# Linear attention inside a four-layer kernel: three of six channel convolutions move from VectorE to GpSimd, with plain evictions ahead of them and one buffer of low blocks

## What was changed

ScalarE copies the raw projections of jobs 3 to 5 from PSUM to one of two buffers. GpSimd then multiplies a job by its four taps in one operation (128 x 1,024 elements), adds the pairs of products that stand one token apart (128 x 512), and adds the two sums two tokens apart (128 x 256) into the channel tile; two zero columns ahead of each product stand for the padding. On GpSimd's list the three jobs come before the keys and queries of the same batch. VectorE keeps jobs 0 to 2, and batch 0 keeps the old way for all six. The waits of TensorE for a free PSUM bank now end with the raw copy for jobs 3 to 5. The low blocks have one buffer. The seven places that passed `conv_step` counts to TensorE's waits and a third `zeroed` count are changed alike and left out below.

```diff
@@ -825,13 +825,14 @@
 
 LOADS, GATE_LOADS, LATE_LOADS = 10, 4, 4
 CONVS = len(JOBS) * (TAPS - 1)
+POOL_FROM, TAPS_STEPS = 3, TAPS - 1
 EARLY_BATCHES = 2 * GROUP_BATCHES
 EARLY_ROWS = EARLY_BATCHES * HALVES
 LAST_ROWS = 3 * GROUP_TILES
 
 
 PER_BATCH = {
-    "tap_ready": len(JOBS), "job_ready": len(JOBS), "conv_step": (TAPS - 1) * len(JOBS), "silu_done": len(JOBS),
+    "tap_ready": len(JOBS), "job_ready": len(JOBS), "conv_step": (TAPS - 1) * POOL_FROM, "pool_step": TAPS_STEPS * (len(JOBS) - POOL_FROM), "silu_done": len(JOBS),
     "square_ready": QK_JOBS, "a_spread": 16 * (1 + DH),
     "norms_ready": QK_JOBS, "ln_ready": QK_JOBS, "rnorm_ready": QK_JOBS, "kq_pool": 2, "kq_vector": 2, "kqg_ready": 2,
     "e_ready": DH, "beta_ready": 2, "scores_ready": DH, "aq_ready": DH, "even_folded": 1, "folded": 2, "inv_step": 2 * (SUB - 1),
@@ -1058,15 +1059,59 @@
 class Channels:
 
 
-    def __init__(self, nc, S, ps, banks, win, taps, chan, square, xnT):
-
-        self.nc, self.S, self.ps, self.banks = nc, S, ps, banks
+    def __init__(self, nc, S, ps, banks, win, taps, chan, square, xnT, raw=None, scaled=None):
+
+        self.nc, self.S, self.ps, self.banks, self.raw, self.scaled = nc, S, ps, banks, raw, scaled
         self.win, self.taps, self.chan, self.square, self.xnT = win, taps, chan, square, xnT
 
     def place(self, j):
 
         col = (j % 2) * SEQ
         return self.ps[0:JOBS[j][1], self.banks[j // 2], col:col + SEQ]
+
+    def wait_convolved(self, engine, b, j):
+
+        if j < POOL_FROM:
+            engine.wait_ge(self.S["conv_step"], at("conv_step", b, (TAPS - 1) * (j + 1)))
+        else:
+            engine.wait_ge(self.S["pool_step"], at("pool_step", b, TAPS_STEPS * (j + 1 - POOL_FROM)))
+
+    def wait_free(self, engine, b, j):
+
+        last_vector = min(j + 1, POOL_FROM)
+        if last_vector:
+            engine.wait_ge(self.S["conv_step"], at("conv_step", b, (TAPS - 1) * last_vector))
+        if j >= POOL_FROM:
+            if b == 0:
+                self.wait_convolved(engine, b, j)
+            else:
+                engine.wait_ge(self.S["tap_ready"], at("tap_ready", b, j + 1))
+
+    def raw_copy(self, act, b, j):
+
+        x = j - POOL_FROM
+        earlier = TAPS_STEPS * (x - len(self.raw)) + 1
+        act.wait_ge(self.S["job_ready"], at("job_ready", b, self.through(j)))
+        act.wait_ge(self.S["pool_step"], at("pool_step", b, earlier) if x >= len(self.raw) else at("pool_step", b, 0))
+        self.nc.scalar.copy(self.raw[x % len(self.raw)], self.place(j)).then_inc(self.S["tap_ready"], 1)
+
+    def pool_conv(self, pool, b, j, chan_free):
+
+        x = j - POOL_FROM
+        scaled, pairs = self.scaled, self.scaled.rearrange("p (a k) t -> p a k t", k=2)
+        raw = self.raw[x % len(self.raw)].rearrange("p (o t) -> p o t", o=1)
+        pool.wait_ge(self.S["pool_step"], at("pool_step", b, TAPS_STEPS * x))
+        pool.wait_ge(self.S["tap_ready"], at("tap_ready", b, j + 1))
+        self.nc.gpsimd.tensor_tensor(scaled[:, :, 2:], raw.to_broadcast([P, TAPS, SEQ]),
+                                     self.taps[:, j, :].rearrange("p (k o) -> p k o", o=1).to_broadcast([P, TAPS, SEQ]),
+                                     ALU.mult).then_inc(self.S["pool_step"], 1)
+        pool.wait_ge(self.S["pool_step"], at("pool_step", b, TAPS_STEPS * x + 1))
+        self.nc.gpsimd.tensor_tensor(pairs[:, :, 1, 2:], pairs[:, :, 1, 2:], pairs[:, :, 0, 1:SEQ + 1], ALU.add
+                                     ).then_inc(self.S["pool_step"], 1)
+        pool.wait_ge(self.S["pool_step"], at("pool_step", b, TAPS_STEPS * x + 2))
+        chan_free(b, j)
+        self.nc.gpsimd.tensor_tensor(self.chan[:, j, :], scaled[:, TAPS - 1, 2:], scaled[:, 1, 0:SEQ], ALU.add
+                                     ).then_inc(self.S["pool_step"], 1)
 
     def through(self, j):
...
@@ -1077,8 +1122,8 @@
         nc, S = self.nc, self.S
         col, m = JOBS[j]
         sharing = [k for k in range(j // 2) if self.banks[k] == self.banks[j // 2]]
-        if sharing:
-            pe.wait_ge(S["conv_step"], at("conv_step", b, (TAPS - 1) * 2 * (sharing[-1] + 1)))
+        for k in sharing[-1:]:
+            self.wait_free(pe, b, 2 * k + 1)
         for c in range(DC):
             mm = nc.tensor.matmul(self.place(j), self.win[:, c, col:col + m], self.xnT[:, c, b * SEQ:(b + 1) * SEQ],
...
@@ -1095,17 +1140,24 @@
 
         j, k = q // (TAPS - 1), 1 + q % (TAPS - 1)
         m = JOBS[j][1]
+        x = j - POOL_FROM
         if k == 1:
             dve.wait_ge(self.S["tap_ready"], at("tap_ready", b, self.through(j)))
+        elif x < 0:
+            dve.wait_ge(self.S["conv_step"], at("conv_step", b, q))
         else:
-            dve.wait_ge(self.S["conv_step"], at("conv_step", b, q))
-        self.nc.vector.scalar_tensor_tensor(self.chan[0:m, j, k:], self.place(j)[:, 0:SEQ - k],
+            dve.wait_ge(self.S["pool_step"], at("pool_step", b, TAPS_STEPS * x + k - 1))
+        ins = self.nc.vector.scalar_tensor_tensor(self.chan[0:m, j, k:], self.place(j)[:, 0:SEQ - k],
                                             self.taps[0:m, j, TAPS - 1 - k:TAPS - k], self.chan[0:m, j, k:],
-                                            ALU.mult, ALU.add).then_inc(self.S["conv_step"], 1)
+                                            ALU.mult, ALU.add)
+        if x < 0:
+            ins.then_inc(self.S["conv_step"], 1)
+        else:
+            ins.then_inc(self.S["pool_step"], 1)
 
     def silu(self, act, b, j):
         m = JOBS[j][1]
-        act.wait_ge(self.S["conv_step"], at("conv_step", b, (TAPS - 1) * (j + 1)))
+        self.wait_convolved(act, b, j)
         self.nc.scalar.activation(self.chan[0:m, j, :], self.chan[0:m, j, :], ACT.Silu
                                   ).then_inc(self.S["silu_done"], 1)
...
@@ -2178,7 +2230,8 @@
         right = sb("right", [P, 2, HALVES, SET])
         gate = sb("gate", [P, 2, HALVES, DH, DV])
         aq = sb("aq", [P, 2, UNITS, 2, P])
-        low = sb("low", [P, 2, UNITS, P])
+        low = sb("low", [P, UNITS, P])
+        raw_jobs, scaled = [sb(f"raw_job{x}", [P, SEQ]) for x in range(2)], sb("scaled", [P, TAPS, SEQ + 2])
 
...
@@ -2331,6 +2384,17 @@
                     nc.gpsimd.tensor_tensor(o[:], o[:], ms[:].to_broadcast([P, HALVES, DH, DV]), ALU.mult
                                             ).then_inc(S["o_done"], 1)
 
+                def chan_free(c, j):
+                    if j < QK_JOBS:
+                        pool.wait_ge(S["kq_vector"], at("kq_vector", c - 1, 2))
+                        pool.wait_ge(S["kq_pool"], at("kq_pool", c - 1, 2))
+                    else:
+                        pool.wait_ge(S["vT_ready"], at("vT_ready", c - 1, 2))
+
+                def pool_conv(c, j):
+                    channels.pool_conv(pool, c, j, chan_free)
+
+                nc.gpsimd.memset(scaled[:, :, 0:2], 0.0).then_inc(zeroed, 1)
                 nc.gpsimd.memset(kq[:], 0.0).then_inc(zeroed, 1)
                 nc.gpsimd.memset(state[:], 0.0).then_inc(zeroed, 1)
...
@@ -2348,6 +2412,8 @@
                 for t in range(BATCH + 2):
                     run(t if t else BATCH, decayed_keys)
                     run(t - 2, gated_outputs)
+                    for j in range(POOL_FROM, len(JOBS)):
+                        run(t + 1, pool_conv, j)
                     run(t + 1, queries)
                     if t == LAST:
...
@@ -2582,7 +2648,6 @@
                     run(c, convolve, 8, 9)
                     run(m, column_product, 3)
                     run(m, column_sum, 3)
-                    run(c, convolve, 9, 10)
                     last(s, newton, 1)
...
@@ -2592,11 +2657,9 @@
                     run(m, column_product, 6)
                     run(m, column_sum, 6)
                     last(m, normalise, 0)
-                    run(c, convolve, 10, 11)
                     run(m, column_product, 7)
                     last(d, pairs.weighted, dve, 2)
                     run(m, column_sum, 7)
-                    run(c, convolve, 11, 12)
                     run(m, column_product, 8)
                     run(m, column_sum, 8)
...
@@ -2717,7 +2774,7 @@
 
                 def copy_low(m, p):
                     act.wait_ge(S["lT_ready"], at("lT_ready", m, p + 1))
-                    nc.scalar.copy(low[:, m % 2, p * 2 * HALVES:(p + 1) * 2 * HALVES, :].rearrange("p u k -> p (u k)"),
+                    nc.scalar.copy(low[:, p * 2 * HALVES:(p + 1) * 2 * HALVES, :].rearrange("p u k -> p (u k)"),
                                    ps[:, L_BANKS[p], :]).then_inc(S["l_ready"], 1)
...
@@ -2854,6 +2911,9 @@
                                    ).then_inc(S["oT_copied"], 1)
 
                 def tap(c, j):
+                    if j >= POOL_FROM:
+                        channels.raw_copy(act, c, j)
+                        return
                     if j < QK_JOBS:
                         act.wait_ge(S["kq_pool"], at("kq_pool", c - 1, 2))
...
@@ -3041,7 +3101,7 @@
 
```

(30 more changed lines are left out.)

## The computation

```python
def short_conv(x, w):
    K = w.shape[1]                                   # 4 taps
    xp = jnp.pad(x, ((0, 0), (K - 1, 0), (0, 0)))
    y = sum((xp[:, i:i + x.shape[1], :] * w[:, i] for i in range(K)))
    return jax.nn.silu(y)
def _step(S, xs):
    qt, kt, vt, gt, bt = xs
    S = S * jnp.exp(gt)[..., None, None]
    pred = jnp.einsum('bhk,bhkv->bhv', kt, S)
    delta = (vt - pred) * bt[..., None]
    S = S + jnp.einsum('bhk,bhv->bhkv', kt, delta)
    return (S, jnp.einsum('bhk,bhkv->bhv', qt, S))
q = short_conv(hidden_states @ Wq, conv_wq).reshape(b, t, NUM_HEADS, HEAD_K)
k = short_conv(hidden_states @ Wk, conv_wk).reshape(b, t, NUM_HEADS, HEAD_K)
v = short_conv(hidden_states @ Wv, conv_wv).reshape(b, t, NUM_HEADS, HEAD_V)
...
o = o * jax.lax.rsqrt(jnp.mean(o * o, -1, keepdims=True) + EPS) * norm_weight
o = o * jax.nn.silu(gate)
return o.reshape(b, t, VALUE_DIM) @ Wo
```

## The kernel as it stood

| | before |
|---|---|
| median of 3 runs | 1155.38 us (1154.66 to 1156.15) |
| profiled execution: time, span | 1155.83 us, 1154.1 us |
| granted TensorE clock, mean | 0.966 of full speed |
| TensorE (PE) busy | 1108.1 us (96%) |
| VectorE (DVE) busy | 847.6 us (73%) |
| ScalarE (ACT) busy | 660.7 us (57%) |
| GpSimd (POOL) busy | 209.7 us (18%) |

### Profiler output for the unedited kernel

The page is one execution under the profiler, slowest core; times in us unless marked ns, Lnnn a source line. Parts: engine busy times, 40 slices in busy tenths (PEclk is TensorE's granted clock), DMA queues, the critical chain, the costliest instruction groups (busy, mean ns, idle before and its releaser), DMA issues. The chain is left out here.

```text
span 1154.1 us, 27294 instructions
## 1 busy us (share of the span) xinstructions
PE 1108.1 (96%) x10254; PEld 952.5 (83%) x10254; DVE 847.6 (73%) x2559; ACT 660.7 (57%) x1735; POOL 209.7 (18%) x246
## 2 busy tenths in 40 slices
PE   7999999999999998999999999989899999998898
PEld 6799899889989998788888889866767777777787
DVE  6888468757856785767777764798978988888454
ACT  5755555555555553554334443457848977876552
POOL 0422222232223221441000000031022012210110
PEclk9999999999999999999999999978869999998899
DMA  9100000000000003001000000020010011000323
GB/s 295 63 14 1 2 1 1 1 1 1 2 1 1 1 1 115 24 1 29 1 1 1 1 1 1 32 60 32 2 35 32 3 34 33 34 2 3 104 69 105
DMA packets 26721, 32.95 MB, mean 29 GB/s; under 512 B 4976, under 2 KB 21984, under 8 KB 26592
## 3 DMA queue, kind: packets, MB, share of 16 engines
q1 hardware_dynamic: 26592, 31.22, 8.8%
HBM read 29.04 MB, written 2.17 MB: 27 GB/s over the span
## 5 line engine op out<-in xcount | busy, mean ns | idle before, releaser
L1607 PE MATMUL b_ps<-ln_high,b_high 128*128 128x512 f32 x256 | 101.4, 396 | 1.0 <-ACT gate_up_raw L1520 1.0
L727 PE MATMUL a_ps<-a_wo_high,a_oT 128*128 128x256 f32 x512 | 101.2, 282 | 0.1
L1607 PE MATMUL b_ps<-ln_low,b_high 128*128 128x512 f32 x256 | 100.6, 393 | 0.0
L1607 PE MATMUL b_ps<-ln_high,b_low 128*128 128x512 f32 x256 | 100.3, 392 | 0.0
L343 DVE TENSOR_TENSOR a_ps<-a_ps,causal 128x256 f32<-128x256 f32 x128 | 54.6, 427 | 61.3 <-PE a_ps L674 61.3
L326 POOL TENSOR_TENSOR a_probs<-a_probs,a_inv 128x256 f32<-128x256 f32 x64 | 40.2, 628 | 323.0 <-DVE a_inv L368 323.0
L1641 PE MATMUL b_ps<-b_wd_high,b_mid 128*128 128x256 f32 x512 | 97.8, 286 | 0.0
L1520 ACT ACTIVATE gate_up_raw<-b_ps 128x512 f32<-128x512 f32 x64 | 37.5, 597 | 93.2 <-PE b_ps L1607 93.0
L1405 DVE TENSOR_TENSOR gate_up_raw<-gate_up_raw,b_ps 128x512 f32<-128x512 f32 x64 | 42.9, 685 | 60.1 <-ACT gate_up_raw L1520 33.8
L534 ACT CAST a_oT<-a_ps 128x512 fp32r<-128x512 f32 x64 | 37.5, 587 | 85.1 <-PE a_ps L705 85.0
L727 PEld LDWEIGHTS a_ps<-a_wo_high,a_oT 128*128 128x128 f32 x512 | 82.5, 188 | 2.3 <-issue 0.2
(11 more groups left out here) (445 smaller groups left out, 3208.8 us busy)
## 6 DMA issues: line engine op xcount, KB each, us to landing
gate_up_raw<-a_scratch SPq DMA_DIRECT2D x8, 768.0 KB, 3.8
gate_up_raw<-in_D_main SPq DMA_DIRECT2D x8, 304.5 KB
x<-in_hidden SPq DMA_DIRECT2D x4, 512.0 KB, 11.2
a_raw<-in_A_q SPq DMA_DIRECT2D x4, 512.0 KB, 8.5
gate_up_raw<-in_A_o SPq DMA_DIRECT2D x1, 2048.0 KB, 13.8
gate_up_raw<-in_B_g SPq DMA_DIRECT2D x2, 1024.0 KB, 8.2
gate_up_raw<-in_B_u SPq DMA_DIRECT2D x1, 2048.0 KB, 8.5
out<-x SPq DMA_DIRECT2D x8, 256.0 KB, 2.9
```

The costliest lines, as they stand in the source:

```text
L727: mm = nc.tensor.matmul(ps[:, out_bank(job), 0:HID], opart, wpart, start=(k == 0 and j == 0), stop=(k == QUARTER - 1 and j == len(passes) ...
L1607: mm = nc.tensor.matmul(ps[:, bank, :], wpart, xpart, start=(j == 0), stop=(j == len(passes) - 1))
```

## Measured

Change in run time: +1.6%.

| | before | after |
|---|---|---|
| median | 1155.77 us (4 runs, 1154.66 to 1160.45) | 1176.09 us (4 runs, 1172.85 to 1177.81) |
| ratio after to before | | 1.0161 (95% interval 1.0135 to 1.0188) |
| profiled execution: span, mean granted clock | 1154.1 us, 0.966 | 1174.7 us, 0.961 |
| DVE busy, instructions | 847.6 us, 2559 | 864.3 us, 2496 |
| POOL busy | 209.7 us | 290.7 us |

A forecast was written before the change was run, and what follows sets the result against it. The prediction took TensorE to bound steady rounds, with VectorE on the chain in the second round. From 1155.4 us it took 3 for the VectorE steps and 1 for the clock, giving 1151.4 us, range 1144 to 1157.

The forecast's parts named there:

- The nine steps leave VectorE: Late in each round, nine VectorE steps of about 0.39 us go; in the second round this saves about 3 us.
- Steady rounds gain nothing: In steady rounds of about 37.1 us the chain of waits runs over TensorE alone, so 3.5 us of VectorE buys nothing.
- GpSimd needs 4.3 us for a job: GpSimd's three operations take about 4.3 us a job; keys and queries move to about 923.5, before the scores at 925.38.
- The rival that was given its price: GpSimd needs 6 us a job, seven rounds each lose over 1 us, about 1160 us in all; slower had chance 0.16.
- The single buffer of low blocks is free: The single low-block buffer adds no wait, since ScalarE writes it only behind the last reader.
- The sum, 1155.4 - 3 - 1: Whole kernel: 1155.4 us less 3 for VectorE steps in the second round and 1 for the clock gives 1151.4 us.
- A denser TensorE may keep its clock: Behind TensorE's gap before 840, a half-clock stretch may keep more clock: 1 us, mean of nothing and about 6.

## Review

### Why the prediction was wrong: GpSimd's time was counted as free for VectorE

The main cause of the slower kernel: while a GpSimd operation that reads SBUF runs, VectorE's instructions with two SBUF tensors do not proceed. The nine convolution steps went to GpSimd in the very stretch in which VectorE makes 15 column products of that kind, so each round took 2.7 us of steps off VectorE and put 4.7 us of waiting into its products and 0.6 into its scans. The state, which VectorE writes in that stretch, came late, and TensorE waited for it: 8.1 us in four waits, against 0.2 us before. With the same GpSimd operations run on idle memory beside the old VectorE work, the kernel took 1187.95 us, 2.7% more than without them; with GpSimd's operations cut to 8 of 256 tokens and all else as in the changed kernel, it took 1147.72 us, 1.1% less than the kernel before, where the change as made is 1.6% above it. The loss is not one of clock: the kernel after took 1172.9 to 1177.8 us with a mean granted clock of 0.960 to 0.963, and the executions of the kernel before with that clock, measured beside the other kernels, took 1159.8 to 1161.4 us.

The Trainium skill, page "SBUF — State Buffer", section "Who interferes with whom", states that a VectorE instruction with two SBUF inputs contends with a GpSimd instruction that reads SBUF, and that one with at most one SBUF input (outside modes of VectorE that use both of its ports) does not. The page's section "Summary: rules for kernel authors" adds that of two such instructions the one that issues second "fully blocks" until the first finishes. The traces agree: a column product that started 0.08 us behind GpSimd's 1.89 us operation took 2.07 us and ended 0.26 us behind it, alone it takes 0.38; the sums (one SBUF input) stayed at 263 ns; the convolution steps that read PSUM and SBUF stayed at 472, and in the kernel with GpSimd's load added the 31 of them that started inside a GpSimd operation took 0.46 to 0.48 us.

Step by step:

- *The nine steps leave VectorE, 9 x 0.39 = 3.5 us a round, worth 3 us in the second round, and 1 us more for the clock.* The steps left, but they were 2.7 us of VectorE's busy time (32.4 to 29.7 us a round with GpSimd's operations cut to 8 tokens). That kernel is 1.1% (13 us) below the kernel before, more than the 4 us forecast. In the profiled executions its second round is 1.05 us shorter at about the same clock (42.90 us at 0.92 against 43.95 at 0.91), and its later ones stand at the pace of TensorE. The rest goes with the granted clock: its four executions ran at 0.972 to 0.977 of full speed, 18 of 19 of the kernel before at 0.958 to 0.971. At 0.977 the two took 1145.27 and 1149.05 us. Whether the smaller VectorE load brought the higher clock stays open. The 1 us set down for the clock was called a mean of nothing and 6, which it is only if nothing is given a weight of five in six.
- *Steady rounds gain nothing, as the chain there is TensorE's.* Right for a smaller VectorE load: 36.95 us a round against 37.1. But the same rows should have been read the other way too. VectorE was busy for 32.4 us of a 37.1 us round, and part of the rest waits on TensorE, so added VectorE time soon lengthens the rounds. It came so before the sum of busy time reached the round: with VectorE busy for 32.8 to 34.6 us, the four rounds that had taken 36.8 to 37.4 us took 39.0 (at a clock of 1.00) to 40.6 (at 0.96), because the longer products stand ahead of the state for which TensorE waits.
- *GpSimd needs 4.3 us for a job, and the keys and queries behind it are still in time.* Right, though a straight line through the two rows that it used (0.71 us for 256 elements, 1.47 for 768) gives 3.65 us for the three operations, and the other 0.6 has no source: measured were about 4.1 us for a job, the GpSimd keys ready at 931.3 and the scores starting at 934.8 in one round. The rival that was given its price, a GpSimd too slow with keys after the scores, did not happen.
- *The single buffer of low blocks is free.* Right: 1156.51 us with it alone, ratio 0.9984 (0.9959 to 1.0009).
- *The sum, 1155.4 - 3 - 1.* This is where it failed. It had no term for what GpSimd's 12 us of operations do to VectorE at the same time; "VectorE and GpSimd slow each other" stood in half a sentence of the rival, without a price. Even that way ended at 1160 us, 16 short of what came. The missing term is worth 2.7 to 2.8% of the time, some 31 us, over seven times the gain that was forecast. The rows to see it were there. GpSimd is busy for 6 us of a round of the kernel before, almost none of it during the column products, but where the two engines met, the clash shows (lines below this list). With the operands of the products (two SBUF tensors, nothing from PSUM) and their number in the stretch it could have been priced.
- *A denser TensorE may keep its clock.* Not shown either way. In the later rounds after, windows of 0.96 and 0.91 appear where the kernel before ran at 1.00, but its round at 0.78 (43.4 us) ran at 1.00 after (37.8 us). The place of the slow stretch moves, so what the clock adds inside the rounds is not separated from the rest here.

The clash in the trace of the kernel before: a VectorE product of 384 elements with two SBUF inputs (ns: least, median, most; then its longest instance) and the GpSimd operation beside that instance:

```profile
L2426 DVE TENSOR_TENSOR cb_inv16T<-cb_inv,cb_sides x8: 547/548/1333, 797.4 to 1071.3; 128x384 f32<-128x384 f32 x8
...
1071.32 1.33 DVE L2426 TENSOR_TENSOR cb_inv16T<-cb_inv,cb_sides 128x384 f32<-128x384 f32 x1
...
1070.43 1.81 POOL L2328 TENSOR_TENSOR cb_o<-cb_o,cb_gate 128x768 f32<-128x768 f32 x1 [29.86 <-issue]
```

It took 1.33 us instead of 0.55 and ended 0.41 us behind GpSimd's operation. In the same way the longest column product of that kernel (0.68 us, where others of its size took 0.49) began inside a GpSimd operation.

How the size of GpSimd's operations matters: with the first one cut in four (one for each tap) GpSimd worked longer, 305.6 against 290.7 us, and the kernel took 1158.76 us, ratio 0.9991 (0.9970 to 1.0012) to the kernel before. The parts take 0.6 to 0.7 us each, so a VectorE instruction beside them waits for less than that instead of up to 1.9 us, and in-order work behind it, the state above all, is less late: TensorE waited for it for 1.0 us instead of 8.1. The move is then even, not a gain.

Open: an order in which GpSimd's operations fall beside VectorE work with PSUM or one SBUF input was not tried, nor were smaller parts for the second and third operation.

### What to carry to other kernels

Before work moves from VectorE to GpSimd, count the VectorE instructions with two SBUF tensors that run in the same stretch, and price each GpSimd operation as VectorE time lost if they can meet; one GpSimd microsecond there is not free. Read for the receiving side, too, how much room the bounding engine leaves in a round, since time lost beyond it comes back in every round. If the move is wanted all the same, make GpSimd's operations short, which here brought the loss back to nothing, and try to put them beside VectorE work that reads PSUM or one tensor, which no kernel here did as a whole.

### What the runs showed of the hardware that was not expected

- Blocked time is recorded as duration: column products of 156 and 180 elements show 2.07 and 2.06 us instead of 0.41 and 0.47, with no idle time before them and no releaser. In a profile this looks like a slow instruction; the spread between least, median and most (199, 382 and 2073 ns) and GpSimd's timeline tell it apart.
- Cutting GpSimd's 1.9 us operation of each job into four, 2.3 to 3.4 us in sum, made the whole kernel 1.7% faster.
- Executions of one kernel on one chip differ by up to 13.5 us (1149.05 to 1162.58 in 19 runs), and the ends of that range are those with the highest and the lowest mean clock (0.977 and 0.958).
